# Four Fourier layers on one core: the first tile of each pass from SBUF staging, the last groups reordered

### What is the reference?

```python
for i in range(L):                                   # L = 4
    x_ft = jnp.fft.rfft2(v)                          # v: (64, 32, 64, 64)
    out1 = jnp.einsum('bixy,ioxy->boxy', x_ft[:, :, :12, :12], W1)
    out2 = jnp.einsum('bixy,ioxy->boxy', x_ft[:, :, -12:, :12], W2)
    x1 = jnp.fft.irfft2(out_ft, s=(64, 64))          # out_ft: zero but for out1, out2
    x2 = jnp.einsum('bcxy,cd->bdxy', v, w_w[i]) + w_b[i]
    v = x1 + x2
    v = (v - mean) * rsqrt(var + eps) * bn_g[i] + bn_b[i]     # mean, var over (0, 2, 3)
    if i < L - 1: v = relu(v)
# 1x1 projection, class token, attention, experts: not touched by the change
```

### What was edited?

For each of the six ky pairs GpSimd now copies the first quad's part of the staging straight into the first tile in SBUF (`first_tile`, four DMAs a pair), and the read of tile 0 from DRAM is gone. GpSimd also issues the last four stores of the mix (`store_inverse` of the last pair, second half). The last six groups run in the order (5,0) (5,1) (4,2) (4,3) (5,2) (5,3) of (pair, group) instead of in plain order, and ScalarE copies four and VectorE two of them, where ScalarE copied all six. The staging of pair 4 lies 2048 elements further on. The norm's sums are in two parts: those of modes 0 and 1 and of the skip branch at mode 6, and one weighted sum over all at the end. The norm's steps stand between the last groups, and its matmul writes bank 0 instead of bank 4.

```diff
-        sums_oo, sums_ox = take(KY), take(2 * KY)
-        weighed = take(KY)
+        energy = take(3 * KY + 2)
+        sums_oo, sums_ox = energy[:, 0:KY], energy[:, KY:3 * KY]
+        lone_energy, other_energy = energy[:, 3 * KY:3 * KY + 1], energy[:, 3 * KY + 1:3 * KY + 2]
+        energy_w, weighed = take(3 * KY + 2), take(3 * KY + 2)
...
+        x_pair = [view(at, 4096).rearrange("p (e n) -> p e n", e=2)
+                  for at in (A_G, A_P, A_G, A_P, A_G + 2048, A_P)]
...
+        LAST_SIX = ((KYH - 1, 0), (KYH - 1, 1), (KYH - 2, 2), (KYH - 2, 3), (KYH - 1, 2), (KYH - 1, 3))
+
+        def place_of(n):
+
+            return divmod(n, 4) if n < GROUPED - 6 else LAST_SIX[n - (GROUPED - 6)]
+
+        def turn_of(p, r):
+
+            return GROUPED - 6 + LAST_SIX.index((p, r)) if (p, r) in LAST_SIX else 4 * p + r
+
         def chunk(l, n):
 
-            return 2 * ((n // 2 + first_half(l)) % 2) + n % 2
+            r = place_of(n)[1]
+            return 2 * ((r // 2 + first_half(l)) % 2) + r % 2
...
-            for n in groups:
-                steps.append(("inverse", n, 0))
-            return steps + [("sums", 0, 0), ("norm", 0, 0)]
+            tail = [("inverse", n, 0) for n in groups]
+            return steps + tail[0:1] + [("sums", 0, 0)] + tail[1:2] + [("root", 0, 0)] + tail[2:3] + [("norm", 0, 0)] + tail[3:]
...
+        LAST_BANKS = (6, 4, 2, 6, 4, 6)
+        LAST_BEFORE = (17, None, None, 18, 19, 21)
+        LAST_BY = (0, 0, 1, 0, 1, 0)
+
         def inverse_bank(n):
-            return 6 if n < LAST_GROUPS else (6, 0, 2)[(n - LAST_GROUPS) % 3]
+            return 6 if n < LAST_GROUPS else LAST_BANKS[n - LAST_GROUPS]
+
+        def evac_by(n):
+
+            return LAST_BY[n - LAST_GROUPS] if n >= LAST_GROUPS else 0 if n % 2 else 1
 
         def evac_of(l, n):
 
-            own = LAST_GROUPS // 2
-            if n >= LAST_GROUPS:
-                return 0, (own + AHEAD) * l + own + n - LAST_GROUPS + 1
-            return (0, (own + AHEAD) * l + n // 2 + 1) if n % 2 else (1, own * l + n // 2 + 1)
+            who = evac_by(n)
+            whole = sum(evac_by(i) == who for i in range(GROUPED))
+            return who, whole * l + sum(evac_by(i) == who for i in range(n + 1))
...
-        def half_stored(l, p):
+        def half_stored(l, p, i):
+
+            return 64 * ((KYH // 2 - (p % 2 and i)) * l + p // 2)
+
+        def first_written(l, p):
 
             return 64 * (KYH // 2 * l + p // 2)
...
-            b, c, p = inverse_bank(n), chunk(l, n), n // 4
-            both = view((A_G, A_P)[p % 2], 4096).rearrange("p (e n) -> p e n", e=2)
-            return copy(both[:, :, 512 * c:512 * c + 512], ps[:, b:b + 2, :])
+            b, c, p = inverse_bank(n), chunk(l, n), place_of(n)[0]
+            return copy(x_pair[p][:, :, 512 * c:512 * c + 512], ps[:, b:b + 2, :])
+
+        def staging_free(eng, l, n):
+
+            p, r = place_of(n)
+            eng.wait_ge(ix_st[2 * (p % 2) + r // 2], half_stored(l, p, r // 2))
+            if p >= 2:
+                eng.wait_ge(g_first[p % 2], first_written(l, p))
+
+        def store_inverse(eng, l, p, i):
+
+            for n in range(2):
+                wait_group(eng, l, turn_of(p, 2 * i + n))
+            j = (i + first_half(l)) % 2
+            both = x_pair[p].rearrange("p e (q n) -> p e q n", n=128)
+            stored = late_half if (p, i) == (KYH - 1, 1) else ix_st[2 * (p % 2) + i]
+            for e in range(2):
+                for t in range(2):
+                    eng.dma_start(half_d[t, 8 * j:8 * j + 8, 2 * p + e].rearrange("q r g n -> (r g) q n"),
+                                  both[64 * t:64 * t + 64, e, 8 * j:8 * j + 8]).then_inc(stored, 16)
+
+        def first_tile(eng, l, p):
+
+            for n in range(2):
+                wait_group(eng, l, turn_of(p, n))
+            q = ORDER[l][0]
+            for t in range(2):
+                for e in range(2):
+                    row = 64 * t + 4 * (2 * p + e)
+                    eng.dma_start(gtile[0][row:row + 4].rearrange("r g n -> r (g n)").rearrange("r (g n) -> r g n", g=16),
+                                  x_pair[p][64 * t:64 * t + 64, e, 128 * q:128 * q + 128]).then_inc(g_first[p % 2], 16)
...
-                    store_inverse(l, p, 0)
-                    store_inverse(l, p, 1)
-
-                store_inverse(l, KYH - 2, 0)
-                store_inverse(l, KYH - 1, 0)
-                store_inverse(l, KYH - 2, 1)
-                j = first_half(l)
-                sp.wait_ge(ix_st[j], half_stored(l, KYH - 2) + 64)
-                sp.wait_ge(ix_st[2 + j], half_stored(l, KYH - 1) + 64)
-                g_load(l, 0)
-                store_inverse(l, KYH - 1, 1)
-                sp.wait_ge(ix_st[1 - j], half_stored(l, KYH - 2) + 64)
+                    store_inverse(sp, l, p, 0)
+                    store_inverse(sp, l, p, 1)
+
+                store_inverse(sp, l, KYH - 2, 0)
+                store_inverse(sp, l, KYH - 1, 0)
+                store_inverse(sp, l, KYH - 2, 1)
+                sp.wait_ge(ix_st[0], half_stored(l, KYH, 0))
+                sp.wait_ge(ix_st[2], half_stored(l, KYH + 1, 0))
+                sp.wait_ge(ix_st[1], half_stored(l, KYH - 2, 1))
+                sp.wait_ge(g_first[0], first_written(l, KYH - 2))
                 g_load(l, 1)
+                sp.wait_ge(ix_st[1], half_stored(l, KYH, 1))
+                sp.wait_ge(g_first[0], first_written(l, KYH))
                 g_load(l, 2)
...
-                for j in range(2):
-                    sp.wait_ge(ix_st[2 + j], half_stored(l, KYH - 1) + 64)
+                sp.wait_ge(ix_st[2], half_stored(l, KYH + 1, 0))
+                sp.wait_ge(late_half, 64 * (l + 1))
...
+                if l < PASSES:
+                    for p in range(KYH):
+                        first_tile(pool, l, p)
+                    store_inverse(pool, l, KYH - 1, 1)
...
-                        act.wait_ge(ix_st[2 * (n // 4 % 2) + chunk(l, n) // 2], half_stored(l, n // 4))
+                        staging_free(act, l, n)
                         inverse_evac(nc.scalar.copy, l, n).then_inc(ix_ev[0], 1)
-                    elif what == "norm":
+                    elif what == "root":
...
-                p, b, c = n // 4, inverse_bank(n), chunk(l, n)
+                (p, r), b, c = place_of(n), inverse_bank(n), chunk(l, n)
                 if n % 2 == 0:
-                    pe.wait_ge(kx_turned, 2 * (KYH * l + p) + n % 4 // 2 + 1)
+                    pe.wait_ge(kx_turned, 2 * (KYH * l + p) + r // 2 + 1)
                 if n == 0:
                     pe.wait_ge(x2_ev, mode_of(l, 1) + 1)
-                elif n <= LAST_GROUPS:
+                elif n < LAST_GROUPS:
                     wait_group(pe, l, n - 1)
-                elif n < LAST_GROUPS + 3:
-                    pe.wait_ge(mix_sq, mode_of(l, KY - 2 + n - LAST_GROUPS - 1) + 1)
+                elif n == LAST_GROUPS + 1:
+                    pe.wait_ge(x2_ev, mode_of(l, KY - 1) + 1)
+                elif n == LAST_GROUPS + 2:
+                    pe.wait_ge(mix_sq, mode_of(l, KY - 1) + 1)
                 else:
-                    wait_group(pe, l, n - 3)
+                    wait_group(pe, l, LAST_BEFORE[n - LAST_GROUPS])
...
-                nc.tensor.matmul(ps[:, 4, 0:2], average, cols2, start=True, stop=True).then_inc(cols_full, 1)
+                nc.tensor.matmul(ps[:, 0, 0:2], average, cols2, start=True, stop=True).then_inc(cols_full, 1)
...
+                elif pair == 0:
+                    pe.wait_ge(var_ready, l + 1)
                 else:
-
-                    wait_group(pe, l, GROUPED - 2 + pair)
+                    wait_group(pe, l, LAST_GROUPS + 2)
...
-                if h == 0:
+                if h == 0 and q == 0:
+                    for parity in range(2):
+                        pe.wait_ge(g_first[parity], first_written(l, KYH))
+                elif h == 0:
                     pe.wait_ge(g_in[s], tile_use(l, q))
...
+                if q == 0 and yh == 0:
+                    for g in (GROUPED - 2, GROUPED - 1):
+                        wait_group(pe, l, g)
...
+            def early_sums(l):
+
+                dve.wait_ge(mix_sq, mode_of(l, 1) + 1)
                 if l:
                     moments = stats.rearrange("p (n k) -> p k n", k=3)
                     link(nc.vector.reduce_sum(f1, sums_x2, AX.X))
@@ -1859,30 +1925,34 @@
                     link(ttr(out=junk_x, in0=by_x, in1=moments[:, 2], scale=1.0, scalar=0.0, op0=ALU.add, op1=ALU.add,
                              accum_out=f2))
                     link(tt(x2_sum, f1, f2, ALU.add))
-                link(nc.vector.reduce_sum(weighed, sums_ox.rearrange("p (u m) -> p u m", m=2), AX.X))
-                link(stt(out=weighed, in0=weighed, scalar=2.0, in1=sums_oo, op0=ALU.mult, op1=ALU.add))
-
-                link(nc.vector.reduce_sum(r1, weighed, AX.X))
-                link(nc.vector.reduce_sum(w01, weighed[:, 0:2], AX.X))
```

(74 more changed lines are left out.)

### What does the profiler show before the change?

How to read it: one execution, slowest core, us unless ns; L and a number is a source line. 1 busy time by engine, 2 the same in 40 slices (tenths; PEclk the granted TensorE clock), 3 DMA queues, 4 the chain that set the end, 5 groups by cost and what they waited for, 6 DMA issues and landing times.

```text
span 1454.3 us, 40344 instructions
## 1 busy us (share of the span) xinstructions
PE 1187.6 (82%) x18183; PEld 682.2 (47%) x18183; DVE 868.2 (60%) x1030; ACT 543.9 (37%) x787; POOL 304.4 (21%) x429
## 2 busy tenths in 40 slices
PE   3569699999969698998897896988989966973587
PEld 3434355555544354555454443544555543223562
DVE  6547277677647457575665663766656644038764
ACT  1135244445435334443344451434444444011150
POOL 5370042020433003202023500420202242100000
PEclk9779699999989899998999897999999988996688
DMA  6358988897526999999981589999999254962001
GB/s 153 71 163 212 233 241 201 214 222 186 138 71 166 225 299 332 317 326 299 291 254 26 151 211 264 347 344 293 286 303 302 80 198 178 334 242 50 2 0 30
DMA packets 162390, 300.22 MB, mean 206 GB/s; under 512 B 29768, under 2 KB 107992, under 8 KB 144996
## 3 DMA queue, kind: packets, MB, share of 16 engines
q1 hardware_dynamic: 144474, 260.28, 60.9%
q0 software_dynamic: 15488, 36.61, 9.3%
q10 hardware_dynamic: 2256, 0.75, 0.2%
HBM read 150.22 MB, written 128.48 MB: 192 GB/s over the span
## 4 chain that ended last, share of the span: by engine, by line
PE 66%; DVE 10%; DMA 7%; ACT 7%; issue 5%; SPq 4%; POOL 0%; DVEq 0%; ACTq 0%
PE ps L1537 15%; PE ps L1573 12%; PE ps L1605 7%; PE ps L1593 6%; PE ps L1470 4%; PE ps L1501 4%; PE ps L1481 3%; PE ps L1562 3%; DMA maps<-arena 2%; PE ps L1553 2%; ACT arena L1355 2%; SPq L1084 2%; PE ps L1667 2%; DMA arena<-half_inverse 1%; PE ps L1456 1%
## 5 line engine op out<-in xcount | busy, mean ns | idle before, releaser
L1573 PEld LDWEIGHTS ps<-arena 48*128 48x128 f32 x3072 | 196.4, 202 | 128.2 <-issue 90.5
L1573 PE MATMUL ps<-arena 48*128 48x128 f32 x3072 | 216.8, 294 | 45.9 <-DMA arena<-half_inverse 35.2
L1023 POOL DMA_DIRECT2D arena<-arena x207 | 120.4, 589 | 560.2 <-ACT arena L1372 559.3
L1355 ACT ACTIVATE arena<-ps,arena 128x1024 f32<-128x1024 f32 x96 | 112.3, 1202 | 253.0 <-PE ps L1573 221.2
L1364 ACT ACTIVATE ps<-ps 128x1024 f32<-128x1024 f32 x144 | 145.5, 1011 | 112.4 <-PE ps L1537 112.1
L1953 DVE STREAM_TRANSPOSE arena<-ps 128x1024 f32<-128x1024 f32 x96 | 177.2, 1930 | 0.0
L1537 PE MATMUL ps<-arena 32*32 32x512 f32 x2944 | 159.0, 624 | 5.0 <-issue 4.3
L1943 DVE STREAM_TRANSPOSE arena<-arena 128x2048 f32<-128x2048 f32 x64 | 144.3, 2291 | 26.8 <-issue 15.7
L1605 PE MATMUL ps<-arena 128*64 128x96 f32 x2304 | 130.0, 266 | 34.5 <-DVE arena L1953 28.9
L1605 PEld LDWEIGHTS ps<-arena 128*64 128x64 f32 x2304 | 110.0, 148 | 93.2 <-issue 54.5
L1593 PE MATMUL ps<-arena 32*32 32x512 f32 x3072 | 149.1, 602 | 5.3 <-DVE arena L1943 3.4
(11 more groups left out here) (309 smaller groups left out, 1357.9 us busy)
## 6 DMA issues: line engine op xcount, KB each, us to landing
half_inverse<-arena SPq DMA_DIRECT2D x144, 256.0 KB, 4.0
arena<-half_inverse SPq DMA_DIRECT2D x96, 384.0 KB, 9.5
maps<-arena SPq DMA_DIRECT2D x112, 256.0 KB, 4.1
maps<-inputs SPq DMA_DIRECT2D x112, 256.0 KB, 7.9
arena<-maps SPq DMA_DIRECT2D x28, 1024.0 KB, 12.5
maps<-arena SPq DMA_DIRECT2D x28, 1024.0 KB, 7.0
inputs<-maps SPq DMA_DIRECT2D x28, 1024.0 KB, 9.9
arena<-in_mode_w POOLq DMA_DIRECT2D x48, 384.0 KB, 7.2
```

The source lines that it names most:

```text
L1023: eng.dma_start(dst, src).then_inc((modes_st[batch % 2], last_st, late_st)[part], 16)
L1355: nc.scalar.activation(half(h_out(l, q), h)[:, 1024 * pair:1024 * pair + 1024], ps[:, 2 * pair:2 * pair + 2, :].rearrange("p b n -> p (b n ...
L1573: last = nc.tensor.matmul(ps[:, b, at:at + 128], gtile[s][rows, 4 * b + 2 * h + n, :], iy[rows, :], start=False, stop=(i >= 2 and n == 1))
```

### How long did it take before?

| | |
|---|---|
| median of 3 runs | 1450.59 us (1448.01 to 1460.77) |
| span of the profiled execution | 1454.3 us |
| TensorE matmul busy | 1187.6 us (82%) |
| VectorE, ScalarE, GpSimd busy | 868.2, 543.9, 304.4 us |
| chain that ended last | TensorE 66%, VectorE 10%, DMA 7%, ScalarE 7%, issue 5%, SyncE's queue 4% |
| end of the last group copy to the first L1573, in each pass | 146.4 to 162.2, 491.7 to 507.3, 867.2 to 883.3 us |

### What happened to the run time?

Faster: a run takes 2.6% less time than it did.

The changed kernel took 1414.26 us (median of 4 runs, 1412.77 to 1421.17) against 1451.14 us for the kernel before (4 runs, 1448.01 to 1460.77). The ratio is 0.9744, with a 95% interval of 0.9700 to 0.9788, so it is faster by 36.9 us in the medians. The profiled execution after has a span of 1413.1 us, against 1454.3 us before.

What follows compares the result with a forecast made beforehand. It took the kernel, where changed, to be bound by a wait for data, the first tile's read. 9.5 + 2 x 7.5 = 24.5 us, plus about 1, gave 1450.6 - 25.5 = 1425 us, 8 times in 10 between 1413 and 1440.

Steps and rivals of the forecast that it cites:

- The binding wait: Start of each pass: TensorE waits for the first tile's read, issued behind eight stores; 35.2 us idle, 11.7 a pass.
- Where the copies start: End of the mix: last group copies end near 146.4 us; the needed group's copy would be done near 144.5.
- Landing: Last pair's small copies: issues end at 147, landing takes 4 to 7 us, first tile whole near 151 to 154.
- A step that missed: tile 1: Second tile of a pass: needed some 15 us after tile 0, read issued a little sooner, so it fits.
- a fifth given back in passes 1 and 2: Passes 1 and 2, TensorE 90% busy, DMA share 1.03: a fifth of the gain lost, leaving 7.5 us each.
- The other parts, 1 us: End of the mix: group copies shared by two engines and a shorter norm give about 1 us more.
- The rival: Pass boundary: full DMA system and late stores return all but 2 us a pass as waits; 1446 us; within 1%: 0.15.

Runs made afterwards that it cites:

- a second comparison: The unaltered changed kernel run once more on one chip with the kernel before: 1414.14 us (4 runs) against 1441.64 us, ratio 0.9802.

### Why was the prediction right, and where its steps were off?

The main cause of the gain is that the first tile no longer goes through DRAM behind the stores. The stretch from a mix's last mode product to the first inverse-y product fell from 24.0 us (mean of six, 23.7 to 24.2) to 13.7 us (mean of six, 13.6 to 14.0). That is 10.2 us a pass and 30.7 us for three. With the copies alone added to the kernel before, the stretch was 14.9 us in the mean and the time 1417.5 us against 1443.0 (ratio 0.970 to 0.994). With the copies taken out of the changed kernel and the tile read back, the time was 1453.3 us against 1443.0. With the last four stores put back behind that read as well, it was 1438.9 us against 1441.6 (ratio 0.994 to 1.001).

The prediction was 1425 us, a gain of 25.5 us, with 1413 to 1440 as its range. The time was 1414.3 us, 1.3 us inside the lower end. Taken from the same 1450.6 us, the 27.5 us that a second comparison gave would come to 1423. Step by step:

- **The binding wait.** It was said that 11.7 us of idle a pass hang on a read that SyncE issues late behind eight stores. That held: the idle put down to the read fell from 35.2 to 7.2 us on the page.
- **Where the copies start.** It was said that the six last group copies end near 146.4 us. They are in one row of 5.59 us from 142.59, so they end at 148.2; 146.4 is the end of the fourth, which is the last one that the read's stores wait for. It was estimated that the reordering would bring this copy to 144.5 us. It came at 146.5, in an execution whose mix ran 1.3 us later, so by these two executions the reordering gave 1.1 us and not 1.9.
- **Landing.** It was estimated at 4 to 7 us after issues that end at 147. The issues ended at 149.5 and TensorE started 3.7 us later. The two errors cancel, which was luck: 153.3 us, or 152.0 when the later mix is taken off, lies in the 151 to 154 us that was said. The gain per pass was 10.2 us where the sum took 9.5.
- **A step that missed: tile 1.** It was said that tile 1 is needed some 15 us after tile 0 and that its read, issued a little sooner, fits, so this wait stood in the sum at nothing. The read was issued at 159.6 us for 160.1, was there at 168.7 us (168.8 before), and TensorE waited for it in every pass: 1.3, 2.5 and 3.4 us. In the kernel before it did not wait there. From a mix's last mode product to the second quad it is now 29.3, 29.8 and 30.2 us, for 38.5, 39.8 and 41.6 before. That is still 9.2, 10.0 and 11.4 us less, so nearly nothing was lost by it. But tile 1 is the next limit: a still shorter gap should bring little as long as it lands so late (argued, not run).
- **A step that was not borne out: a fifth given back in passes 1 and 2.** The DMA share of 1.03 in pass 1 was read as a limit that would take back 2 us of each gain. Waits of about that size did come, for tile 1, but the granted clock gave as much back, which the sum had not counted: at the start of pass 1 it was 0.78 before and 1.00 after, and TensorE's 15.3 us of busy time became 12.0. Over the whole passes no loss is seen, and one of 2 us could not be: pass 1 took 282.8 and 283.7 us in the changed kernel, 282.9 us with the copies alone, and 295.3 and 281.3 us in the two profiles of the kernel before. Pass 2 took 296.7 and 295.3 against 296.8 and 298.2 us. A busy share near one did not show that the bytes set the time: in these traces 1.03 stood beside 281 and beside 326 GB/s and 1.01 beside 237, and in the last 40 us of the changed kernel's pass 1 the share was 0.14.
- **The other parts, 1 us.** With the copies there, the new order, the split norm and the stores by GpSimd take a further 1.2 us off each gap, and the mixes are some 0.6 us longer (54.6 us, for 54.0 in the four of the kernel before that stayed under 56). By the stages some 2 us are left, so the small term is about right, but no timing shows it: the kernel took 1417.5 us with the copies alone (runs of 1406.6 to 1420.8 us) and 1414.3 and 1414.1 us with the whole change.

The sum by these traces is 30.7 us off the gaps less some 2 us in the mixes, near 29 us. The two comparisons gave 36.9 us (ratio 0.970 to 0.979) and 27.5 us (0.976 to 0.985), which lie on either side. The changed kernel took 1414.3 and 1414.1 us in them, so they differ in the kernel before (1451.1 and 1441.6 us). The first holds at least one accident: the profiled execution of the kernel before spent 295.3 us in pass 1, and the same program took 281.3 us there in another execution. How much of such time was in the other runs of that comparison is open, since they left no profile. So of the 11.4 us by which the first gain exceeds the forecast of 25.5, about 3.5 us are the mechanism's and the rest is not explained by the change.

The rival, that the same bytes would keep the DMA system full and all but 2 us a pass would come back as waits, was wrong about the size. The DMA share in the gap stayed (0.92 and 0.91), but the first products needed only copies of 32 KB each, and TensorE had the last of these 3.7 us after it was issued, in the middle of the stores. For the second quad the rival has a point: tile 1 is read behind all the stores, and TensorE waits for it in each pass.

Of this, the Trainium skill, page "DMA: Bandwidth & Descriptors", section "Queues, rings and completion order", says that each DMA engine takes turns between the queues that have work for it. By that rule GpSimd's small copies need not wait for all of SyncE's backlog. The trace fits this: the last four were in use 3.7 us after their issue had ended, where SyncE's read was in use 6.0 us after its own had (156.2 to 162.2). It is no proof, as the read is also the larger transfer. The kernel with tile 0 read back fits the rule as well: with GpSimd's stores issued ahead, SyncE's read was in use after 11.2 us instead of 7.4. There, too, it is no proof, as the stores also came earlier.

### What carries over to other kernels?

When the first consumer of a stage waits on a round trip through DRAM, copy its small share on the chip as soon as each piece is there. Here that was done from another queue than the bulk stores. No run put the copies into the stores' own queue, or the read of the first tile into another one, so what the separate queue is worth by itself is not shown. Then look at what the second consumer waits for, as it may become the next limit. Find the event that the wait really hangs on: one row can hold six instructions, and the fourth may be the one that counts. Before a busy share is read as a limit, profile the kernel before twice, since the spread between its executions (281 and 295 us for one stage) can be larger than the effect that is reasoned about.

### What did the runs show of the hardware that was not expected?

- **The gap cost more than its own length, and this did not become a gain.** In the kernel before TensorE's granted clock was low at the start of a pass, behind some 11 us of idle: 0.78 over the first 16.7 us of pass 1, with 15.3 us busy. In the changed kernel it was 1.00 over 16.2 us there, about the same products, with 12.0 us busy. The first quad of pass 1 still took 15.7 us to the start of the second, for 16.0 before, as the wait for tile 1 took the place of the slow products (in pass 0 it was 15.5 for 14.6 us).
- **Stores issued ahead from a second queue slow a read in the first.** Four stores of 256 KB by GpSimd ahead of SyncE's read made the time from its issue to its use 11.2 us for 7.4, and the kernel 14.4 us slower in its median (1453.3 for 1438.9, in two comparisons whose kernels before took 1443.0 and 1441.6). The place of the stores and their queue changed together.
- **The landing of a small copy.** The 72 copies of 32 KB landed 3.0 us after issue at the least and 3.8 in the median. The Trainium skill, page "DMA: Bandwidth & Descriptors", section "Anatomy of one DMA — SWDGE (gpsimd) path", puts the fixed part at about 2.0 us, which gives an estimate of 2.1 us for 32 KB; these copies, issued while the stores kept the DMA share near 0.9, are above it. In the same trace 63 GpSimd copies of 36 KB landed in 2.0 us in the median, most of them at a share near 0.25, which agrees with the page.
- **One program, two lengths of a stage.** Pass 1 of the kernel before took 295.3 and 281.3 us. Part of it is TensorE's clock (0.93 and 0.96) and longer products. What sets off the falls of the clock in one execution and not in the other stays open.
